# Partition sums of the attention by transposes and a VectorE sum in three of four turns

## The chip, the cores and the metric

The kernel runs on the 8 NeuronCores of one Trainium2 chip. The batch of 32 is split over the cores, so each core works on four samples, and the cores share nothing. The time is device time of the slowest core, in microseconds; the median of the runs counts. A profile shows one execution, taken on the slowest core.

## The reference, cut to what matters

Two layers, each behind a layer norm and a ReLU. The first is an attention whose scores are `q[n] + k[m]` behind a leaky ReLU, with a softmax over the last axis; the second mixes two kernels from Gram matrices.

```python
q = jnp.einsum('c,bcn->bn', wq, x)
k = jnp.einsum('c,bcn->bn', wk, x)
scores = q[:, None, :] + k[:, :, None]
scores = jnp.where(scores > 0, scores, NEG_SLOPE * scores)
att = jax.nn.softmax(scores, axis=-1)
agg = jnp.einsum('bcn,bmn->bcm', x, att)
out = jnp.einsum('oc,bcm->bom', wm, agg) + bm[None, :, None]
...
h = jnp.maximum(_layernorm(x, axis=-1), 0.0)
x = x + _L0_gnn_ref(h, L0_gnn_wq, L0_gnn_wk, adj, L0_gnn_bm)
h = jnp.maximum(_layernorm(x, axis=-1), 0.0)
x = x + _L1_gnn_ref(h, adj, L1_gnn_W_lang, L1_gnn_W_grav, L1_gnn_W_V, L1_gnn_W_O, L1_gnn_gate_logit, L1_gnn_log_sigma)
```

A sample is 256 x 512 (rows `c`, nodes `n`). The softmax needs, for each of 512 nodes `m`, the sum of 512 exponentials over `n`. How this sum is formed is what the change is about.

## The kernel before

Each engine has its own instruction list, written out by hand, and the engines meet only by semaphores. The work goes in turns t = 0 to 5. In turn t the first layer of sample `a = t`, the products of the second layer of sample `b = t - 1` and the last mixing of sample `k = t - 2` run side by side; in turns 1 to 3 samples a and b are both present, in turns 2 and 3 all three. Products are made three times, from a high and a low part of each fp32 operand (lines 246 to 248); in PSUM there are eight banks of 512 fp32 columns.

The unnormalised attention `att` lies with n on the partitions in four tiles: partition p of tile d is node n = 128 d + p, and the 512 columns are m. VectorE makes it in `attention` (L893) and adds the four tiles in `attention_sum` (L902, L904, L906) into `att_sum`, 128 x 512. What is left is a sum over the 128 partitions, and its inverse, spread over all partitions, must come out as the tile `inv_sum`, which scales the messages in `scale_messages` (L876).

- TensorE, `sum_attention` (L1193 to L1197): for each of the four blocks of 128 columns, a block of `att_sum` is the weights and a column of ones the moving operand. The fp32 product gives one column of bank 3, the sums of 128 nodes on 128 partitions. The trace has two records for each of the four fp32 products, so eight passes a turn.
- VectorE, `invert_sums` (L910, L911): waits for `sum_cols_ready`, takes the reciprocal of the four columns into `inv_cols`, 128 x 4.
- TensorE, after a wait for `inv_cols_made` (L1404): `spread` (L1405) turns each column, broadcast along 128 columns, into a block of bank 3, so that bank 3 holds all 512 inverses on every partition.
- ScalarE, `inverse_rows` (L626): copies bank 3 to `inv_sum`.

`spread`, `turn_y`, `turn_nodes` and `turn_kernel` all use the helper `turned` (L1059), a TensorE transpose against the identity.

On TensorE the order in turns 1 to 3 is: four pairs of high products of the messages for the first half of the tiles (`high_messages`, L1206 and L1207), `sum_attention`, the other high products, low products (`low_messages`, L1215), the spread, the other low products, then `y_product` (L1177, L1178) and the rest of the second layer with `turn_y`, `mixed_nodes`, `turn_nodes` (the normalised nodes of sample a) and the spread of `cols`. In turn 3 a `z_product` stands ahead of `y_product`.

On VectorE the order around `invert_sums` in turns 1 to 3 is: `attention_sum`, a low part `z_low`, the two low parts of the attention (`attention_low`), another `z_low` (not in turn 3), the residual of sample k (`add_residual`, L768, turns 2 and 3), `invert_sums`, then `norm_low` of the next sample (h_lo by L241, turns 1 and 2), in turn 1 two low parts of folded weights (`wvo_lo`), then the wait for `inv_sum`, the messages, the residual x2 (L980), the statistics (L678), the normalised nodes (L1002). Turn 0 has its own order of the same parts. SP loads the next sample but one when `x2_made` of both row tiles is there.

Of the kernel before, what the change touches and what calls it, by code (L numbers as in the profile page):

```python
# [18 lines left out]
P = 128  # L19
# [5 lines left out]
AX_X = mybir.AxisListType.X  # L25
# [6 lines left out]
def program(nc, x, adj, adj_t, small_in, w_lang_t, w_grav_t, w_fold, out):  # L32
# [4 lines left out]
    DT = D // P  # L37
    assert C == 2 * P and D == 4 * P and B % 2 == 0 and B >= 4

    with ExitStack() as ctx:  # L40
        def sb(name, shape, dt=F32):
            return ctx.enter_context(nc.sbuf_tensor(name, shape, dt))

        def sem(name):
            return ctx.enter_context(nc.semaphore(name))
# [45 lines left out]
        att_hi = sb("att_hi", [P, DT, D], F32R)  # L91
        att_lo = sb("att_lo", [P, DT, D], F32R)
        att_sum = sb("att_sum", [P, D])
        inv_cols = sb("inv_cols", [P, DT])
        inv_sum = sb("inv_sum", [P, D])
        msg = sb("msg", [P, CT, D])
# [24 lines left out]
        bank = ctx.enter_context(nc.psum_tensor("bank", [P, 8, 512], F32))  # L121
# [67 lines left out]
        att_summed = sem("att_summed")  # L189
        half_summed = sem("half_summed")  # L190
        sum_cols_ready = sem("sum_cols_ready")
        inv_cols_made = sem("inv_cols_made")
        inv_rows_ready = sem("inv_rows_ready")
        inv_sum_made = sem("inv_sum_made")
# [479 lines left out]
        def _(dve):  # L674
# [96 lines left out]
            for t in range(TURNS):  # L771
                has_k, has_b, has_a, has_n = which(t)
                a, b, k, n = t, t - 1, t - 2, t + 1
                k_count, b_count, a_count = t - 1, t, t + 1
# [132 lines left out]

                def invert_sums():

                    dve.wait_ge(sum_cols_ready, a_count)  # L910
                    nc.vector.reciprocal(inv_cols[:], bank[:, 3, 0:DT]).then_inc(inv_cols_made, 1)  # L911

                def mixed_low(b, ct):
                    dve.wait_ge(u_hi_made[ct], b + 1)
# [31 lines left out]
                if has_a:  # L946
                    attention_low(0)
                    if t == 0:
                        invert_sums()
                    attention_low(1)  # L950
# [4 lines left out]
                if has_a and t > 0:  # L955
                    invert_sums()
# [100 lines left out]
        def _(pe):  # L1057
            def turned(dst, src, done=None):
                last = nc.tensor.transpose(dst, src, ident[:])  # L1059
                if done is not None:  # L1060
                    last.then_inc(done, 1)
# [82 lines left out]
            for t in range(TURNS):  # L1144
                has_k, has_b, has_a, has_n = which(t)
                a, b, k = t, t - 1, t - 2
                k_count, b_count, a_count = t - 1, t, t + 1
# [43 lines left out]
                def sum_attention():  # L1191

                    pe.wait_ge(att_summed, a_count)  # L1193
                    for n in range(DT):
                        last = nc.tensor.matmul(bank[:, 3, n:n + 1], att_sum[:, n * P:(n + 1) * P], ones_col,  # L1195
                                                start=True, stop=True)
                    last.then_inc(sum_cols_ready, 1)  # L1197
# [103 lines left out]
                if t == 0:  # L1301
# [8 lines left out]
                    high_messages(0, 1)  # L1310
                    high_messages(1, 0)
                    sum_attention()
                    high_messages(1, 1)
                    low_messages(0, 0)
# [74 lines left out]
                if has_a and t > 0:  # L1389

                    if has_b:
                        pe.wait_ge(z_split[0][1], b_count)
                    if has_k:
                        pe.wait_ge(kt_split, k_count)
                    high_messages(0, 0)
                    high_messages(1, 0)
                    sum_attention()
                    if has_b:
                        pe.wait_ge(z_split[0][0], b_count)
                    high_messages(0, 1)  # L1400
                    high_messages(1, 1)
                    low_messages(0, 0)
                    low_messages(0, 1)
                    pe.wait_ge(inv_cols_made, a_count)  # L1404
                    spread(bank[:, 3, :], inv_cols, inv_rows_ready)  # L1405
                    low_messages(1, 0)
                    low_messages(1, 1)
# [98 lines left out]
```

## Time and profile before

| | |
|---|---|
| Median of 3 runs | 173.68 us (173.44 to 177.04) |
| The profiled execution | 174.16 us |
| Span of its slowest core (core 4), first to last instruction | 172.1 us |
| Spans of the eight cores | 170.3 to 172.1 us |
| Granted TensorE clock, every core | 1.00 of full speed |
| TensorE, VectorE, ScalarE busy | 96%, 79%, 51% of the span |

The time of the execution is 2.06 us above the span. In the profile PE is TensorE's matmul, PEld its weight load, DVE VectorE, ACT ScalarE, POOL GpSimd, SP the queue that issues the transfers; L1195 is line 1195 of the kernel. A matmul's own duration is longer than its step in a stream, because matmuls overlap: what one costs is read from start to start. A line of the timeline may merge several neighbours of a kind (x4), and in brackets it names the idle time of the engine just before and the instruction that ended it.

### The profile page before, as it was taken

To read this page: it belongs to the slowest core of one execution; us is meant where nothing else is said; L and a number is where in the kernel's file an instruction comes from. 1 tells how busy PE (TensorE), PEld (TensorE's weight loads), DVE (VectorE), ACT (ScalarE), POOL (GpSimd) and SP (SyncE) were. 2 spreads that over 40 slices of the span, in tenths; PEclk is the share of its full clock that TensorE was granted. 3 is DMA by queue.
4 is the path that set the end of the run, shared out by engine and by line. 5 is a ranking of instruction groups with operands and counts; after the bars stand their busy time and mean duration, and the time that the engine had idled before them with its cause. 6 is when DMAs were issued, how large, how long until landed. Compare 5 with 4: busy or idle time off the path is not lost.

```text
span 172.1 us, 2888 instructions; the slowest of 8 cores (170.3 to 172.1 us)
## 1 busy us (share of the span) xinstructions
PE 164.5 (96%) x1100; PEld 148.9 (86%) x1100; DVE 135.7 (79%) x334; ACT 87.6 (51%) x153; POOL 22.2 (13%) x40
## 2 busy tenths in 40 slices
PE   6679999999999999999999999999999999999992
PEld 6677788899988989999889889998899899997771
DVE  0589999699999997899956949969539996338982
ACT  3179828787993514467915144556063344442410
POOL 1301445160040040003000400000001300002000
PEclk9999999999999999999999999999999999999999
DMA  6797620920000030000020000000200000000024
GB/s 134 216 302 255 162 94 2 212 92 6 0 0 0 8 118 0 0 4 0 0 122 6 0 0 0 4 0 0 89 37 0 0 0 6 0 0 0 0 89 159
DMA packets 3325, 9.10 MB, mean 53 GB/s; under 512 B 496, under 2 KB 752, under 8 KB 3312
## 3 DMA queue, kind: packets, MB, share of 16 engines
q1 hardware_dynamic: 3168, 8.91, 17.1%
q8 instruction: 9, 0.15, 0.4%
q14 instruction: 4, 0.03, 0.1%
q10 hardware_dynamic: 144, 0.00, 0.0%
HBM read 6.82 MB, written 2.10 MB: 52 GB/s over the span
## 4 chain that ended last, share of the span: by engine, by line
PE 87%; DVE 4%; DMA 4%; ACT 1%; issue 1%; SPq 0%; POOL 0%; DVEq 0%
PE bank L246 16%; PE bank L248 16%; PE bank L247 16%; PE bank L1059 9%; PE bank L1206 5%; PE bank L1178 4%; PE bank L1177 4%; PE bank L1207 4%; PE bank L1215 4%; DMA inv_sum<-in_adj_t 4%; PE bank L1195 2%; PE bank L1229 1%; PE bank L1073 1%; DVE stats L678 1%; PE bank L1082 1%; PE bank L1084 1%
## 5 line engine op out<-in xcount | busy, mean ns | idle before, releaser
L246 PE MATMUL bank<-ht_hi,w_lo 128*128 128x256 f32 x120 | 34.2, 285 | 0.0
L248 PE MATMUL bank<-ht_hi,w_hi 128*128 128x256 f32 x120 | 33.7, 281 | 0.0
L247 PE MATMUL bank<-ht_lo,w_hi 128*128 128x256 f32 x120 | 33.6, 280 | 0.0
L247 PEld LDWEIGHTS bank<-ht_lo,w_hi 128*128 128x128 f32 x120 | 22.6, 189 | 0.1
L246 PEld LDWEIGHTS bank<-ht_hi,w_lo 128*128 128x128 f32 x120 | 22.6, 188 | 0.1
L248 PEld LDWEIGHTS bank<-ht_hi,w_hi 128*128 128x128 f32 x120 | 22.6, 188 | 0.0
L1178 PE MATMUL bank<-z_half,z_hi 128*128 128x256 f32 x64 | 15.5, 283 | 0.0
L1177 PE MATMUL bank<-z_hi,z_lo 128*128 128x256 f32 x64 | 15.5, 283 | 0.0
L241 DVE TENSOR_TENSOR z_lo<-bank,z_hi 128x512 fp32r<-128x512 f32 x16 | 10.9, 684 | 4.7 <-ACT z_hi L527 4.7
L246 PE MATMUL bank<-wvo_hi,ht_lo 128*128 128x512 f32 x32 | 13.6, 424 | 0.0
L387 POOL TENSOR_TENSOR rstd<-var,minus_half 128x2 f32<-128x2 f32 x7 | 5.2, 743 | 64.6 <-DVE var L992 64.3
L1206 PE MATMUL bank<-att_hi,ah_lo 128*128 128x512 f32 x32 | 13.0, 406 | 0.1
L248 PE MATMUL bank<-wvo_hi,ht_hi 128*128 128x512 f32 x32 | 12.7, 395 | 0.0
L247 PE MATMUL bank<-wvo_lo,ht_hi 128*128 128x512 f32 x32 | 12.6, 394 | 0.0
L1207 PE MATMUL bank<-att_hi,ah_hi 128*128 128x512 f32 x32 | 12.6, 393 | 0.0
L527 ACT ACTIVATE z_hi<-bank 128x512 fp32r<-128x512 f32 x16 | 9.4, 587 | 6.1 <-PE bank L248 6.1
L1177 PEld LDWEIGHTS bank<-z_hi,z_lo 128*128 128x128 f32 x64 | 12.2, 191 | 0.1
L1178 PEld LDWEIGHTS bank<-z_half,z_hi 128*128 128x128 f32 x64 | 12.3, 191 | 0.1
L497 ACT ACTIVATE u_hi<-bank 128x512 fp32r<-128x512 f32 x6 | 3.6, 599 | 14.9 <-PE bank L248 14.9
L531 ACT ACTIVATE z_half<-z_hi 128x512 fp32r<-128x512 f32 x16 | 10.1, 634 | 0.5
L876 DVE TENSOR_TENSOR msg<-bank,inv_sum 128x512 f32<-128x512 f32 x8 | 5.2, 686 | 6.3 <-ACT inv_sum L626 6.1
L588 ACT ACTIVATE att_hi<-att 128x1024 fp32r<-128x1024 f32 x8 | 8.1, 1055 | 3.4 <-DVE att L893 3.4
(186 smaller groups left out, 415.0 us busy)
## 6 DMA issues: line engine op xcount, KB each, us to landing
xs<-in_x SPq DMA_DIRECT2D x3, 512.0 KB, 6.6
y_gram<-in_w_fold SPq DMA_DIRECT2D x2, 512.0 KB, 9.4
y_gram<-in_w_lang_t SPq DMA_DIRECT2D x2, 512.0 KB, 5.1
out_x<-x SPq DMA_DIRECT2D x2, 512.0 KB, 2.7
out_x<-x SPq DMA_DIRECT2D x3, 256.0 KB, 2.8
xs<-in_x SPq DMA_DIRECT2D x2, 256.0 KB, 3.2
lang_grav<-in_w_fold SPq DMA_DIRECT2D x1, 512.0 KB, 10.5
x<-in_w_fold SPq DMA_DIRECT2D x1, 512.0 KB, 11.3
```

What stands on the lines that cost most here:

```text
L241: nc.vector.tensor_tensor(lo, full, hi.bitcast(F32), ALU.subtract).then_inc(done, 1)
L246: nc.tensor.matmul(dst, lhs_lo, rhs_hi, start=(begins and n == 0), stop=False)
L247: nc.tensor.matmul(dst, lhs_hi, rhs_lo, start=False, stop=False)
L248: last = nc.tensor.matmul(dst, lhs_hi, rhs_hi, start=False, stop=(ends and n == len(pairs) - 1))
L527: nc.scalar.activation(z_hi[:, w, rows, :], bank[:, 4 + 2 * w + h, :].rearrange("p (t c) -> p t c", t=2), ACT.Copy).then_inc(z_hi_made[w][ ...
L531: nc.scalar.activation(z_half[:, w, rows, :], z_hi[:, w, rows, :].bitcast(F32), ACT.Copy, scale=0.5).then_inc(z_half_made[w][h], 1)
L588: nc.scalar.activation(att_hi[:, 2 * h:2 * h + 2, :], att[:, 2 * h:2 * h + 2, :], ACT.Copy).then_inc(att_hi_made[h], 1)
L1059: last = nc.tensor.transpose(dst, src, ident[:])
L1177: nc.tensor.matmul(dst, z_lo[:, w, e, nodes], z_hi[:, w, e, :], start=n == 0, stop=False)
L1178: last = nc.tensor.matmul(dst, z_hi[:, w, e, nodes], z_half[:, w, e, :], start=False, stop=n == DT - 1)
L1206: nc.tensor.matmul(dst, ah_lo[:, n, outs], att_hi[:, n, :], start=n == 0, stop=False)
L1207: nc.tensor.matmul(dst, ah_hi[:, n, outs], att_hi[:, n, :], start=False, stop=False)
```

## The change

In turn 0 all stays. In turns 1 to 3 `sum_attention` transposes the four blocks of `att_sum` into the four blocks of bank 3, so that the nodes m lie on the partitions and the 128 partial sums of each lie along the columns. `invert_sums` waits for the last of the four (`sum_turned`), sums each block of bank 3 along its columns on VectorE into the new tile `sum_cols`, 128 x 4, waits for that, and takes the reciprocal from there. The semaphore `sum_cols_ready` is used in turn 0 alone. Order and place of all other instructions stay.

```diff
+        sum_cols = sb("sum_cols", [P, DT])
...
+        sum_turned = sem("sum_turned")
+        sum_cols_made = sem("sum_cols_made")
...
                 def invert_sums():
 
-                    dve.wait_ge(sum_cols_ready, a_count)
-                    nc.vector.reciprocal(inv_cols[:], bank[:, 3, 0:DT]).then_inc(inv_cols_made, 1)
+                    if a == 0:
+                        dve.wait_ge(sum_cols_ready, 1)
+                    else:
+                        dve.wait_ge(sum_turned, a)
+                        nc.vector.reduce_sum(sum_cols[:], bank[:, 3, :].rearrange("p (n m) -> p n m", n=DT),
+                                             AX_X).then_inc(sum_cols_made, 1)
+                        dve.wait_ge(sum_cols_made, a)
+                    nc.vector.reciprocal(inv_cols[:], bank[:, 3, 0:DT] if a == 0 else sum_cols[:]).then_inc(
+                        inv_cols_made, 1)
...
                 def sum_attention():
 
                     pe.wait_ge(att_summed, a_count)
+                    if a > 0:
+                        for n in range(DT):
+                            turned(bank[:, 3, n * P:(n + 1) * P], att_sum[:, n * P:(n + 1) * P],
+                                   sum_turned if n == DT - 1 else None)
+                        return
                     for n in range(DT):
                         last = nc.tensor.matmul(bank[:, 3, n:n + 1], att_sum[:, n * P:(n + 1) * P], ones_col,
                                                 start=True, stop=True)
```

## Rows read from the trace of the kernel before

**Rows 1.** The page: busy us (share of the span) xinstructions; granted clock by slices.
```profile
PE 164.5 (96%) x1100; PEld 148.9 (86%) x1100; DVE 135.7 (79%) x334; ACT 87.6 (51%) x153; POOL 22.2 (13%) x40
...
PEclk9999999999999999999999999999999999999999
```

**Rows 2.** The page: the chain that ended last, share of the span by engine.
```profile
PE 87%; DVE 4%; DMA 4%; ACT 1%; issue 1%; SPq 0%; POOL 0%; DVEq 0%
```

**Rows 3.** Timeline, turns 2 and 3: start, us, engine, line, operation, out<-in, count, [idle before].
```profile
87.32 0.18 DVE L911 RECIPROCAL inv_cols<-bank 128x4 f32<-128x4 f32 x1 [0.22 <-PE bank L1195]
...
89.77 0.58 PEld L1059 LDWEIGHTS bank<-ident,inv_cols 128*128 128x128 f32 x4
...
122.88 0.17 DVE L911 RECIPROCAL inv_cols<-bank 128x4 f32<-128x4 f32 x1
...
124.79 0.58 PEld L1059 LDWEIGHTS bank<-ident,inv_cols 128*128 128x128 f32 x4
```

**Rows 4.** Timeline, turn 1, around the reciprocal and the spread.
```profile
52.64 0.17 DVE L911 RECIPROCAL inv_cols<-bank 128x4 f32<-128x4 f32 x1
...
53.31 0.58 PEld L1059 LDWEIGHTS bank<-ident,inv_cols 128*128 128x128 f32 x4
53.53 0.60 PE L1059 MATMUL bank<-ident,inv_cols 128*128 128x128 f32 x4
```

**Rows 5.** Timeline of TensorE, turn 2, around the eight passes.
```profile
86.10 0.40 PE L1207 MATMUL bank<-att_hi,ah_hi 128*128 128x512 f32 x1
86.34 0.95 PE L1195 MATMUL bank<-ones_col,att_sum 128*128 128x1 f32 x8
...
87.46 0.39 PE L1207 MATMUL bank<-att_hi,ah_hi 128*128 128x512 f32 x1
87.69 0.40 PE L1206 MATMUL bank<-att_hi,ah_lo 128*128 128x512 f32 x1
```

**Rows 6.** Timeline of TensorE, turn 2, around the four transposes of `turn_y`.
```profile
94.94 0.28 PE L1177 MATMUL bank<-z_hi,z_lo 128*128 128x256 f32 x1
95.06 0.28 PE L1178 MATMUL bank<-z_half,z_hi 128*128 128x256 f32 x1
95.19 0.60 PE L1059 MATMUL bank<-ident,y_gram 128*128 128x128 f32 x4
...
95.86 0.39 PE L247 MATMUL bank<-wvo_lo,ht_hi 128*128 128x512 f32 x1
```

**Rows 7.** Groups by line and shape: count | busy us, mean ns | idle before <-releaser.
```profile
L876 DVE TENSOR_TENSOR msg<-bank,inv_sum 128x512 f32<-128x512 f32 x8 | 5.2, 686 | 6.3 <-ACT inv_sum L626 6.1 <-PE bank L1215 0.2
...
L1059 PE MATMUL bank<-ident,y_gram 128*128 128x128 f32 x32 | 4.8, 272 | 0.0
...
L241 DVE TENSOR_TENSOR w_lo<-lang_grav,w_hi 128x1024 fp32r<-128x1024 f32 x1 | 1.2, 1219 | 0.0
...
L850 DVE TENSOR_REDUCE q_max<-bank 128x1 f32<-128x128 f32 x4 | 1.2, 289 | 0.6 <-PE bank L1059 0.5
```

**Rows 8.** Timeline, turn 0: VectorE's last sums and the passes that wait for them.
```profile
20.09 0.68 DVE L904 TENSOR_TENSOR inv_sum<-att 128x512 f32<-128x512 f32 x1
...
20.81 0.69 DVE L906 TENSOR_TENSOR att_sum<-att_sum,inv_sum 128x512 f32<-128x512 f32 x1
...
21.56 0.97 PEld L1195 LDWEIGHTS bank<-ones_col,att_sum 128*128 128x128 f32 x8 [0.20 <-DVE att_sum L906]
21.62 0.99 PE L1195 MATMUL bank<-ones_col,att_sum 128*128 128x1 f32 x8
```

**Rows 9.** Waits: us in total, times, longest us.
```profile
DVE msg L876 <- ACT inv_sum L626: 6.1, 2, 3.2
```

**Rows 10.** Timeline, end of turn 1: normalised nodes, their transposes, VectorE's next wait.
```profile
61.95 1.00 DVE L1002 TENSOR_SCALAR att<-x,mv,rstd 128x512 f32<-128x512 f32 x2
...
64.97 1.02 PEld L1059 LDWEIGHTS bank<-ident,att 128*128 128x128 f32 x8
...
66.02 0.69 DVE L241 TENSOR_TENSOR u_lo<-bank,u_hi 128x512 fp32r<-128x512 f32 x1 [1.07 <-ACT u_hi L497]
```

## Prediction, made before the changed kernel was run

> **What bounds the kernel now.** I read the page first. TensorE is busy for 96% of the span, VectorE for 79%, and the granted clock is full in every slice [rows 1]. The chain that ended last runs through TensorE for 87% of its length and through VectorE for 4% [rows 2]. So a microsecond taken from TensorE in the middle of the program is a microsecond of the end, and VectorE sets the end only where TensorE has to wait for it. The change takes work from TensorE and gives work to VectorE, so the next view is the timeline, engine against engine, around the four calls of sum_attention: which of the two comes last to the transposes that spread `inv_cols` (I call them the spread; they stand behind the wait for `inv_cols_made`).
>
> In turn 2 (and alike in turn 3) TensorE is far behind VectorE there: the reciprocal starts at 87.32 us and the weight load of the spread at 89.77 [rows 3]. In turn 1 they are close: VectorE starts the reciprocal at 52.64 and ends it at 52.81, and the weight load of the spread starts at 53.31 [rows 4]. VectorE doesn't wait for TensorE there: the row notes no idle time before the reciprocal, so VectorE reaches it at 52.64 whatever TensorE does. This is the place that decides.
>
> **What is removed from TensorE.** In turn 2 the last matmul before the sums starts at 86.10, the eight passes of L1195 follow at 86.34, and the second matmul behind them starts at 87.46 [rows 5]: 1.36 us. Without the passes these two steps would take 2 x 0.23 us (87.69 - 87.46). The eight passes therefore cost 0.90 us a turn. Turn 3 shows the same starts, 35.02 us later, and turn 1 the same distance.
>
> **What is added to TensorE.** Four transposes of a 128x512 fp32 tile in SBUF into one bank stand in the trace already: the ones of `turn_y`. The matmul before them starts at 95.06, the second one behind them at 95.86 [rows 6]: 0.80 us, of which 0.12 (95.06 - 94.94) and 0.23 would pass without them. They cost 0.45 us. They are four records, one for each transpose, where the four old matmuls left eight, so fp32 data doesn't make a second pass here. TensorE gains 0.90 - 0.45 = 0.45 us a turn, 1.35 in three turns, if nothing makes it wait. The other end for the price is four transposes that don't overlap, at the mean of one row, 272 ns [rows 7]: 1.09 us. I take 0.45, since the nearest rows show a group of four with its neighbours.
>
> The Trainium skill speaks against transposes: "TensorE: Matmul & The Clock Gate", section "Part 4: PE-mode transpose", gives some 275 ns for one in a kernel's context. The rows have 272 ns for one too, but starts some 0.11 us apart, so by the trace four cost 0.45 us; by the page's figure taken as a cost each, an estimate, four would cost 1.1 us.
>
> **What is added to VectorE.** One sum of 512 fp32 elements from PSUM into four columns. No such row exists. The nearest is the maximum of q_max, a TENSOR_REDUCE of 128 elements from PSUM: 289 ns. What an element more costs is read from two-input operations: 686 ns for 512 and 1219 ns for 1024, so 533 / 512 = 1.04 ns [rows 7]. Then 512 elements take 289 + 384 x 1.04 = 0.69 us, as much as the two-input operation of that size. Bounds: 0.29 us below (q_max itself, a quarter of the elements), and above 1.22 us, the row of 1024 elements (as if each took two steps) [rows 7]. I take 0.69. A dependent instruction on VectorE starts about 0.04 us after the one it waits for has ended (20.09 + 0.68 = 20.77 to 20.81, [rows 8]), so the reciprocal moves back by 0.69 + 0.04 = 0.73 us, and all that is queued behind it on VectorE too: `norm_low` (h_lo), in turn 1 two splits of the folded weight, and scale_messages, for which ScalarE and then the layer norm wait. The reciprocal now reads SBUF in place of PSUM; I leave it at its 0.17 us, since four elements are nearly all fixed cost.
>
> The Trainium skill also warns of this operation: "VectorE: DVE Perf Modes", section "Rules for kernel authors", calls tensor_reduce the slowest one and expects its base rate. The 1.04 ns an element of the rows agree with a base rate, and the sum stands.
>
> **Turn 2.** VectorE comes free of the add of the residual 0.22 us before the reciprocal's 87.32, at 87.10; the transposes end before that, since the passes, which take 0.45 us more, released the reciprocal at 87.32. The sum runs to about 87.79, the reciprocal from 87.83 to 88.01. TensorE comes to the spread at 89.77 - 0.45 = 89.32 [rows 3]. 1.3 us are left, no wait. VectorE's delay of 0.7 us is hidden by its idle time before the messages, for which it waits for the spread's copy: 6.1 us in two waits, the longer one 3.2 [rows 9]. Gain 0.45 us.
>
> **Turn 3.** The reciprocal starts at 122.88, after the residual; it becomes 123.61 and ends at 123.78, and a release reaches TensorE some 0.06 us later (VectorE's sum ends at 20.81 + 0.69 = 21.50, L1195's load starts at 21.56 [rows 8]): 123.84. TensorE comes at 124.79 - 0.45 = 124.34 [rows 3]. 0.5 us are left. VectorE then sits idle until the spread is copied, the other of the two waits. Gain 0.45 us. From here on everything waits on TensorE again, so the end moves with it.
>
> **Turn 1.** VectorE: sum 52.64 to 53.33, reciprocal 53.37 to 53.54, release at TensorE 53.60. TensorE would come at 53.31 - 0.45 = 52.86, so it waits 0.74 us. What this costs against before is less, because a load that isn't held up runs 0.22 us ahead of its matmul (53.31 and 53.53, [rows 4]) and one that was waited for runs 0.06 ahead (21.56 and 21.62, [rows 8]): the first transpose moves from 53.53 to 53.66, 0.13 us later. I take 0.15 us lost, a trifle more for a group whose loads all start behind a wait. Bounds: with a sum of 0.29 us, 0.25 gained; with 1.22 us, 0.68 lost, and then 0.03 in turn 3.
>
> VectorE's own delay of 0.73 us in turn 1 goes on to the messages, the statistics and the normalised nodes. L1002 ends at 62.95, so 63.68; the transposes that read it load at 64.97, so 1.3 us are left there. At 66.02 VectorE waits 1.07 us for a copy that follows TensorE [rows 10], which takes up the rest. If that cover were gone, 0.73 in place of 0.15 would reach the end. No DMA is added; the load of x behind `x2_made` is issued by SP 0.73 us later, and its data are first read by norm_stats in turn 2, behind all of the products that open that turn.
>
> **Sum.** -0.45 - 0.45 + 0.15 = -0.75 us. The profiled execution took 174.16 us (span 172.1 and 2.06 around it), so 173.41; its time lies 0.48 above the median of the runs shown, 173.68, which gives 172.93.
>
> **The rivals.**
> *A cheaper sum (chance 0.08).* At 0.29 us turn 1 gains 0.25: -1.15 us, 172.5. For it, q_max's row; against it, that every 512-element row reading PSUM takes 0.68 us or more. The full 1.35 is out: even before, the reciprocal ended at 52.81, and 52.86 leaves no room for a sum.
> *VectorE takes it back (0.20).* Either the sum takes 1.22 us (-0.90 + 0.68 + 0.03 = -0.19), or the 0.73 us of turn 1 reaches TensorE whole (-0.17): 173.5, no change one could see. For it, that VectorE is continuously busy around turn 1's reciprocal; against it, the 1.07 us of idle time at 66.02.
> *Slower: transposes that don't overlap (0.05).* At 0.272 us each a group costs 1.09 in place of 0.90: +0.19 in turns 2 and 3, and in turn 1 TensorE arrives at 53.50, still ahead of VectorE, so +0.15: +0.53 us, 174.2. It decides from 0.83 us a group on. Against it: [rows 6].
> The figure of 275 ns in the Trainium skill ("TensorE: Matmul & The Clock Gate", "Part 4: PE-mode transpose") would mean this case, if it were a cost; the trace doesn't bear that out.
> *Slower: a lower clock (0.03).* Four transposes more and a hole of 0.74 us could let the granted clock fall from its level of 2.4 GHz to 1.2; from 0.75 us of TensorE work at half speed on, the gain is gone; 1.5 us of it give +0.75, 174.4. Against it: all 40 slices have 9 tenths or more of the clock [rows 1], among them the first ones, in which TensorE runs nothing but the 34 transposes of the warm-up and then waits for loads.
>
> **How the numbers follow.** The forecast, a gain of 0.5 to 1.0 us with turns 2 and 3 whole and turn 1 a small loss, has 0.64: 172.9, its own range 172.7 to 173.2. The range reaches over the cheaper sum (172.5) and the one that VectorE takes back (173.5), widened by the 0.2 to 0.5 us by which the executions shown lie apart: 172.2 to 174.0. All cases lie within 2% (3.5 us, about what a measurement of this kernel can tell from no change); the rests are for what I don't see: faster 0.01, same 0.96, slower 0.03.
>
> **What would show it.** In the profile after: the transposes in place of L1195 in turns 1 to 3, with 0.80 us from the matmul before them to the second one behind; a TENSOR_REDUCE of 128x512 into four columns of about 0.69 us; in turn 1 an idle stretch of TensorE of 0.5 to 0.8 us before the spread, released by the reciprocal, and none in turns 2 and 3; VectorE's wait at 66.02 shrunk by some 0.6 us. I'm wrong if TensorE waits in turn 2 or 3 as well, if the reduce takes over 1.3 us, if the normalised nodes of turn 1 become late for their transposes, or if a slice shows a clock below 1.00.

## The result, and the profile after

The changed kernel takes 172.6 us (median of 20 runs) against 174.12 us for the kernel before beside it (20 runs). The medians stand over all runs and differ by 1.5 us; over the fast runs alone the ratio is 0.9897, 95% interval 0.9874 to 0.9920, so about 1.8 us less. That is within 2%, and the forecast of 172.9 us lies near it, but the gain is more than twice the 0.75 us of the sum. Most of this section and the next is about that difference.

The page of after is that of core 0, whose span of 171.0 us is the longest; the median of the eight spans is 169.05 us, before 171.05. Core 0 is longest because of its start: ScalarE waits 2.1 us there for a load of the folded weights (third fence), ahead of all that the change touches. The page's busy times, granted clock and chain answer to [rows 1, 2]:

```profile
PE 161.7 (95%) x1088; PEld 146.0 (85%) x1088; DVE 137.9 (81%) x337; ACT 87.6 (51%) x153; POOL 22.2 (13%) x40
...
PEclk9999999999999999999999999999999999999999
...
PE 71%; DVE 16%; DMA 7%; issue 1%; SPq 1%; ACT 1%; POOL 0%; DVEq 0%
```

TensorE is busy 2.8 us less, though 12 instructions fewer account for only part of that; VectorE has three instructions and 2.2 us more. The chain of core 0 runs through VectorE for 16%; new in it, against core 4 before, is VectorE's work from 40 to 55 us, up to the sum and reciprocal of turn 1. The groups by line of core 4 (the core of the rows before), which answer to [rows 7]:

```profile
L879 DVE TENSOR_TENSOR msg<-bank,inv_sum 128x512 f32<-128x512 f32 x8 | 5.2, 686 | 3.6 <-ACT inv_sum L629 3.4
...
L917 DVE TENSOR_REDUCE sum_cols<-bank 128x4 f32<-128x512 f32 x3 | 2.0, 678 | 0.0
...
L1069 PE MATMUL bank<-ident,att_sum 128*128 128x128 f32 x12 | 1.8, 272 | 0.0
```

The wait on core 0 that made its start late:

```profile
ACT z_hi L477 <- DMA lang_grav<-in_w_fold: 2.1, 1, 2.1
```

The timeline of core 4, around the transposes of turn 2 and the spread of turns 1, 2 and 3; it answers to [rows 3 to 5] and [rows 10]:

```profile
53.73 0.68 DVE L917 TENSOR_REDUCE sum_cols<-bank 128x4 f32<-128x512 f32 x1
54.44 0.18 DVE L920 RECIPROCAL inv_cols<-sum_cols 128x4 f32<-128x4 f32 x1
54.67 0.41 PEld L1069 LDWEIGHTS bank<-ident,inv_cols 128*128 128x128 f32 x4 [1.13 <-DVE inv_cols L920]
54.67 0.65 PE L1069 MATMUL bank<-ident,inv_cols 128*128 128x128 f32 x4 [0.71 <-DVE inv_cols L920]
...
67.14 0.69 DVE L244 TENSOR_TENSOR u_lo<-bank,u_hi 128x512 fp32r<-128x512 f32 x1 [0.39 <-ACT u_hi L500]
...
86.88 0.39 PE L1222 MATMUL bank<-att_hi,ah_hi 128*128 128x512 f32 x1
87.12 0.60 PE L1069 MATMUL bank<-ident,att_sum 128*128 128x128 f32 x4
87.47 0.48 PE L1221 MATMUL bank<-att_hi,ah_lo 128*128 128x512 f32 x1
87.78 0.40 PE L1222 MATMUL bank<-att_hi,ah_hi 128*128 128x512 f32 x1
88.01 0.68 DVE L917 TENSOR_REDUCE sum_cols<-bank 128x4 f32<-128x512 f32 x1
88.72 0.18 DVE L920 RECIPROCAL inv_cols<-sum_cols 128x4 f32<-128x4 f32 x1
...
90.10 0.58 PEld L1069 LDWEIGHTS bank<-ident,inv_cols 128*128 128x128 f32 x4
...
123.72 0.18 DVE L920 RECIPROCAL inv_cols<-sum_cols 128x4 f32<-128x4 f32 x1
...
124.34 0.58 PEld L1069 LDWEIGHTS bank<-ident,inv_cols 128*128 128x128 f32 x4
```

In turn 1 TensorE waits for the reciprocal, 0.71 us; in turns 2 and 3 its load comes 1.20 and 0.44 us after the reciprocal has ended, and there is no wait. This is what the prediction said. What it did not say is in rows that the change does not touch. In turn 4 the 60 matmuls of `z_product` run without a break: no sample is left for the attention. First and last of the 60, timeline of core 4, first before, then after:

```profile
138.02 0.28 PE L246 MATMUL bank<-ht_hi,w_lo 128*128 128x256 f32 x1
...
145.02 0.28 PE L248 MATMUL bank<-ht_hi,w_hi 128*128 128x256 f32 x1
```

```profile
137.51 0.28 PE L249 MATMUL bank<-ht_hi,w_lo 128*128 128x256 f32 x1
...
144.20 0.28 PE L251 MATMUL bank<-ht_hi,w_hi 128*128 128x256 f32 x1
```

Before, 7.00 us for 59 steps, 118.7 ns each; after, 6.69 us, 113.4 ns each, on every core. The instructions are the same and none of them waits. Over all turns, the 371 steps from one such matmul directly to the next have a median of 118 ns before and 114 after (core 4; means 119.9 and 116.5).

### The profile page after: what moved, and what is told of

The parts are those of the page before. It is cut to its first block, busy times and chain, and to the rows that moved or that the text cites. A ratio compares the mean times of both kernels' runs of the same rounds, so it can differ in the third digit from the quotient of the medians.

```text
span 171.0 us, 2867 instructions; the slowest of 8 cores (168.0 to 171.0 us)
## 1 busy us (share of the span) xinstructions
PE 161.7 (95%) x1088; PEld 146.0 (85%) x1088; DVE 137.9 (81%) x337; ACT 87.6 (51%) x153; POOL 22.2 (13%) x40
## 4 chain that ended last, share of the span: by engine, by line
PE 71%; DVE 16%; DMA 7%; issue 1%; SPq 1%; ACT 1%; POOL 0%; DVEq 0%
PE bank L249 13%; PE bank L251 13%; PE bank L250 13%; PE bank L1069 9%; DMA lang_grav<-in_w_fold 7%; PE bank L1188 4%; PE bank L1187 4%; PE bank L1230 4%; PE bank L1221 3%; PE bank L1222 3%; DVE z_lo L244 2%; DVE stats L681 2%; DVE att_lo L244 1%; DVE att L896 1%; PE bank L1083 1%
## 5 line engine op out<-in xcount | busy, mean ns | idle before, releaser
L244 DVE TENSOR_TENSOR att_lo<-att,att_hi 128x1024 fp32r<-128x1024 f32 x8 | 9.5, 1215 | 0.0
```

Source lines behind the costliest of these rows:

```text
L244: nc.vector.tensor_tensor(lo, full, hi.bitcast(F32), ALU.subtract).then_inc(done, 1)
```

## The experiments

**Theories.** *Own work:* the gain is what the change does, and the terms of the sum are too small. *Placement:* the new tile `sum_cols` (16 bytes a partition, which take a place of 32) stands ahead of `inv_cols`, so that all the later tiles lie 32 bytes further on, `ht_hi` and `ht_lo` among them; `w_hi` and `w_lo` lie ahead of it and stay. This makes the z products quicker, with or without the change's own work.

To keep the differing starts of the cores out, the table has stretches, medians over the eight cores from start times in the traces. "Stretch" runs from the copy of `inv_sum` in turn 0 to the first transpose of the last `turn_kernel`; in each kernel the cores lie within 0.15 us of one another. "Turn" runs from `spread_q` (the transpose of `q_part` early in a turn) to the copy of `inv_sum`, "between" from the copy of turn 1 to `spread_q` of turn 2.

| kernel | turn 1 | between | turn 2 | turn 3 | stretch |
|---|---|---|---|---|---|
| before | 15.24 | 18.04 | 18.42 | 16.98 | 139.10 |
| after | 15.35 | 17.89 | 17.72 | 16.36 | 137.02 |
| sum_last | 15.34 | 18.06 | 17.94 | 16.54 | 138.33 |
| pad_only | 14.92 | 17.86 | 18.19 | 16.82 | 137.46 |
| turn1_old | 14.92 | 17.88 | 17.72 | 16.36 | 136.58 |
| turn1_early | 14.43 | 18.64 | 17.72 | 16.36 | 136.83 |
| early_copy0 | 14.44 | 18.14 | 17.72 | 16.36 | 136.37 |
| sum_twice | 16.07 | 17.89 | 17.72 | 16.54 | 137.93 |

**pad_only: the placement without the change.** The kernel before with an unused tile.

```diff
+        pad = sb("pad", [P, DT])
         inv_cols = sb("inv_cols", [P, DT])
```

> The kernel before with one unused tile of 128x4 fp32 at the place in SBUF where the change puts sum_cols, so that every tile from inv_cols on lies 32 bytes further, as in the changed kernel. Theory A (addresses): the starts of the z products step by 114 ns in place of 118, and the median span of the cores falls by 1.1 to 1.4 us, to about 169.8 (ratio about 0.993). Theory B (the speed of the stream comes from the passes that are gone): the step stays 118 ns, the median span 171.0, ratio 1.000.

171.9 us, ratio 0.9904 (0.9883 to 0.9925). The stretch falls by 1.64 us and the 60 matmuls of turn 4 take 6.69 us; first and last of them, timeline of core 4:

```profile
136.29 0.28 PE L247 MATMUL bank<-ht_hi,w_lo 128*128 128x256 f32 x1
...
142.98 0.28 PE L249 MATMUL bank<-ht_hi,w_hi 128*128 128x256 f32 x1
```

A tile that no instruction reads or writes gives most of the measured gain. By means on core 4, an estimate, the z products are worth 371 x 3.4 ns = 1.3 us of it, and the 85 steps of `mixed_nodes`, which also read ht, 85 x 3.4 ns = 0.3 us.

**sum_last: the change without the placement.** The changed kernel with the new tile behind all the others, so that no tile moves.

```diff
-        sum_cols = sb("sum_cols", [P, DT])
         inv_cols = sb("inv_cols", [P, DT])
...
         kt_lo = sb("kt_lo", [P, CT, C], F32R)
+        sum_cols = sb("sum_cols", [P, DT])
```

> The changed kernel with sum_cols allocated last, so that every other tile lies where it lay before. Theory A: the z products step by 118 ns, turns 2 and 3 gain 0.45 us each, turn 1 loses 0.1 to 0.15, the median span falls by 0.7 to 0.9 us to about 170.2 (ratio about 0.995 to 0.996). Theory B: 114 ns and a median span of 169.1, as in the changed kernel (ratio about 0.990).

173.0 us, ratio 0.9981 (0.9956 to 1.0006): by the whole time it can't be told from no change. By the stretch it gains 0.77 us, in turn 1 a loss of 0.10, in turn 2 a gain of 0.48, in turn 3 of 0.44. The 60 matmuls of turn 4 take 7.01 us. Turn 1, timeline of core 4:

```profile
51.85 0.18 DVE L920 RECIPROCAL inv_cols<-sum_cols 128x4 f32<-128x4 f32 x1
52.08 0.41 PEld L1069 LDWEIGHTS bank<-ident,inv_cols 128*128 128x128 f32 x4 [0.78 <-DVE inv_cols L920]
52.08 0.65 PE L1069 MATMUL bank<-ident,inv_cols 128*128 128x128 f32 x4 [0.36 <-DVE inv_cols L920]
```

**turn1_old: the eight passes kept in turn 1.** The changed kernel with the transposes in turns 2 and 3 only; VectorE's part (`invert_sums`) follows suit and is left out of the cut.

```diff
...
-                    if a > 0:
+                    if a > 1:
                         for n in range(DT):
                             turned(bank[:, 3, n * P:(n + 1) * P], att_sum[:, n * P:(n + 1) * P],
```

> The changed kernel with the eight passes kept in turn 1 (transposes in turns 2 and 3 alone). If the wait in turn 1 costs a little more than the transposes save there: no idle stretch of TensorE before the spread of turn 1, median span 0.1 to 0.15 us below the changed kernel's 169.1. If the delay of VectorE costs more than TensorE's wait shows: 0.3 us or more below. If turn 1 gains as the others do: 0.3 to 0.45 us above.

171.44 us, ratio 0.9893 (0.9857 to 0.9928); the stretch is 0.44 us under that of after, all of it in turn 1 (14.92 in place of 15.35). So in the changed kernel turn 1 costs 0.43 us, not the 0.10 of sum_last. The quicker z products bring TensorE 0.32 us earlier to the spread (turn 1 of pad_only against before), where it must now wait for a VectorE that comes no earlier: it gets nothing of them in this turn.

**turn1_early: the reciprocal of turn 1 one step earlier on VectorE**, between the two calls of `attention_low`.

```diff
                     attention_low(0)
-                    if t == 0:
+                    if t < 2:
                         invert_sums()
...
-                if has_a and t > 0:
+                if has_a and t > 1:
                     invert_sums()
```

> The changed kernel with invert_sums of turn 1 moved on VectorE from behind the z_low that follows attention_low(1) to between attention_low(0) and attention_low(1). VectorE then ends the reciprocal at about 51.9 us of core 4's clock in the profile of before, ahead of TensorE. If the order on VectorE alone makes turn 1's loss: no wait before the spread in turn 1, and the median span 0.5 to 0.6 us below the changed kernel's 169.1. If something else holds turn 1 (the delay of all of VectorE's later work by 0.7 us): no gain, 169.0 to 169.2.

171.79 us, ratio 0.9888 (0.9859 to 0.9916). Turn 1 falls to 14.43 us, 0.49 under turn1_old, but "between" rises by 0.76. Timeline of core 4:

```profile
50.09 0.18 DVE L920 RECIPROCAL inv_cols<-sum_cols 128x4 f32<-128x4 f32 x1
...
50.97 0.58 PEld L1069 LDWEIGHTS bank<-ident,inv_cols 128*128 128x128 f32 x4
...
54.41 1.29 DVE L879 TENSOR_TENSOR msg<-bank,inv_sum 128x512 f32<-128x512 f32 x2
...
55.14 1.34 ACT L644 ACTIVATE msg<-msg,small 128x512 f32<-128x512 f32 x2 [2.71 <-DVE msg L879]
...
56.38 1.06 ACT L547 ACTIVATE y_gram<-bank 128x512 f32<-128x512 f32 x2
57.07 0.42 PEld L1069 LDWEIGHTS bank<-ident,y_gram 128*128 128x128 f32 x4 [0.74 <-issue]
57.10 0.63 PE L1069 MATMUL bank<-ident,y_gram 128*128 128x128 f32 x4 [0.56 <-ACT y_gram L547]
```

TensorE no longer waits at the spread, but at `turn_y`: the copy of y (L547) stands on ScalarE behind the two relus of the messages (L644), which wait 2.71 us for VectorE's messages. VectorE had only changed the order of its work, and its load reached TensorE by way of ScalarE's queue.

**early_copy0: the copy of y(0) ahead of the relus**, in turn 1, on top of turn1_early.

```diff
                     for ct in range(CT):
+                        if t == 1 and ct == 0:
+                            copy_y(0)
                         act.wait_ge(msg_scaled[ct], a_count)
...
-                if has_b:
+                if has_b and t != 1:
                     copy_y(0)
```

> turn1_early with one more thing moved: in turn 1 ScalarE copies y(0) ahead of the two relus of the messages, not behind them. Theory (turn1_early's 0.6 us in turn 1 came back as a wait of TensorE for this copy, which stood behind relus that waited for VectorE): the y products of path 0 end about 54.4 us into that span and the first relu starts at 55.1, so the copy fits ahead of it; TensorE's wait of 0.56 to 0.74 us at turn_y(0) goes, inv_sum copy to spread of cols in turn 1 falls from 12.58 to 11.8 to 12.0 us, and the stretch from the inv_sum copy of turn 0 to the last turn_kernel from 136.8 to 136.1 to 136.3, the time to about 171.2. Rival: VectorE's lateness reaches TensorE by another way too (the norm and turn_nodes behind u_lo): the wait moves to turn_nodes and the stretch stays at 136.7 or so.

171.21 us, ratio 0.9830 (0.9793 to 0.9868), a gain between 1.3 and 2.1%. Its stretch and that of early_pad, below, are the shortest here. "Between" falls from 18.64 to 18.14, the stretch to 136.37. Expected were 136.1 to 136.3, so it falls just short, and 0.26 us are still above the 17.88 of turn1_old. Timeline of core 4:

```profile
54.52 0.60 ACT L547 ACTIVATE y_gram<-bank 128x512 f32<-128x512 f32 x1 [2.23 <-PE bank L1190]
55.02 1.34 ACT L646 ACTIVATE msg<-msg,small 128x512 f32<-128x512 f32 x2
...
56.24 0.60 PE L1071 MATMUL bank<-ident,y_gram 128*128 128x128 f32 x4
...
63.32 1.28 DVE L244 TENSOR_TENSOR u_lo<-bank,u_hi 128x512 fp32r<-128x512 f32 x2
...
64.12 0.19 PEld L249 LDWEIGHTS bank<-adj_t_hi,h_lo 128*128 128x128 f32 x1 [0.27 <-issue]
```

The wait at `turn_y` is gone. A new one of 0.27 us stands at the first features of turn 2. In the code TensorE waits there for `u_split[0]`, the first of the two u_lo (the low parts of the result of `mixed_nodes`), which VectorE ends at about 64.0; the profile names no releaser, so this is read from the order, not shown. VectorE itself has no idle time left before u_lo, where it had 0.39 us in after.

**sum_twice: VectorE's sum done twice** in turns 1 to 3.

```diff
                         nc.vector.reduce_sum(sum_cols[:], bank[:, 3, :].rearrange("p (n m) -> p n m", n=DT),
                                              AX_X).then_inc(sum_cols_made, 1)
-                        dve.wait_ge(sum_cols_made, a)
+                        dve.wait_ge(sum_cols_made, 2 * a - 1)
+                        nc.vector.reduce_sum(sum_cols[:], bank[:, 3, :].rearrange("p (n m) -> p n m", n=DT),
+                                             AX_X).then_inc(sum_cols_made, 1)
+                        dve.wait_ge(sum_cols_made, 2 * a)
```

> The changed kernel with VectorE's sum over the transposes done twice in turns 1 to 3: 0.68 us of VectorE more in each, the same result. Theory (the sum stands on the path in turn 1 only, where the spread load starts 0.23 us after the reciprocal; in turn 2 there are 1.38 us and in turn 3 0.61 us from reciprocal to load, of which 0.23 is the least): turn 1 (spread_q to inv_sum copy) longer by 0.65 to 0.7, turn 2 by nothing, turn 3 by about 0.3; stretch from the inv_sum copy of turn 0 to the last turn_kernel 137.0 to about 138.0. Rival, VectorE's share (81%) makes it the bound in every turn: each turn longer by 0.6 to 0.7, stretch about 139.0. Rival, TensorE sets all three: no change, 137.0.

172.71 us; the stretch is 137.93, 0.91 above after: 0.72 in turn 1, nothing in turn 2, 0.18 in turn 3. The weight loads of the spread on core 4 (timeline):

```profile
53.49 0.41 PEld L1072 LDWEIGHTS bank<-ident,inv_cols 128*128 128x128 f32 x4 [1.84 <-DVE inv_cols L923]
...
123.52 0.41 PEld L1072 LDWEIGHTS bank<-ident,inv_cols 128*128 128x128 f32 x4 [0.38 <-DVE inv_cols L923]
```

The turns differ as the theory said: only turn 1 pays the whole price, turn 3 less than the 0.3 us expected, and VectorE's share of 81% alone says nothing.

**Which tile's place counts.** Five kernels, each the kernel before with unused tiles of 16 bytes (32 with the rest of their place) or, in pad_64, of 64 bytes:

```diff
@@ pad_64 @@
+        pad = sb("pad", [P, 16])
         inv_cols = sb("inv_cols", [P, DT])
@@ pad_ht @@
+        pad = sb("pad", [P, DT])
         ht_hi = sb("ht_hi", [P, 2, DT, C], F32R)
         ht_lo = sb("ht_lo", [P, 2, DT, C], F32R)
+        pad2 = sb("pad2", [P, DT])
         z_hi = sb("z_hi", [P, 2, DT, C], F32R)
@@ pad_z @@
+        pad = sb("pad", [P, DT])
         z_hi = sb("z_hi", [P, 2, DT, C], F32R)
@@ pad_w @@
+        pad = sb("pad", [P, DT])
         w_hi = sb("w_hi", [P, 2, DT, D], F32R)
@@ pad_w_ht @@
+        pad = sb("pad", [P, DT])
         w_hi = sb("w_hi", [P, 2, DT, D], F32R)
...
+        pad2 = sb("pad2", [P, DT])
         ht_hi = sb("ht_hi", [P, 2, DT, C], F32R)
```

> The kernel before, with an unused tile of 64 bytes a partition ahead of inv_cols in place of the 16 bytes (a place of 32) of pad_only. The stepped quantity is the distance from one start to the next of the matmuls that multiply w_hi/w_lo with ht_hi/ht_lo (z_product): 118 ns before, 114 ns in the changed kernel and in pad_only. Theory of placement (the place of the later tiles within 64 bytes counts, w being 32 off): a shift by 64 puts every later tile where it was within 64 bytes, so the step stays 118 ns and the stretch from the inv_sum copy of turn 0 to the last turn_kernel 139.1 us, the time that of before, about 173.6. Rival, the moved code or the mere distance between tiles counts (any shift helps): 114 ns, stretch 137.4, about 171.9.

> The kernel before, with ht_hi and ht_lo alone 32 bytes on (a second unused tile behind them makes the shift of z_hi and all later tiles 64 bytes; inv_cols, inv_sum, msg unmoved). Theory that the place of the moving operand ht of the z products sets their step: 114 ns, and most of the 1.7 us of pad_only: stretch about 137.4 to 137.9, time about 172. Rival, another tile that pad_only moved counts (inv_sum, msg, z, y_gram, lang_grav, kt, by contention of the other engines): 118 ns, stretch 139.1, time 173.6.

> The kernel before, with z_hi, z_lo, z_half, y_gram, lang_grav, u and kt 32 bytes on, ht_hi and ht_lo unmoved. Theory that ht's place sets the step: z products stay at 118 ns, stretch about 139.1, time about 173.6. Rival, the place of what ScalarE and VectorE write or what the later products read counts: step 114 ns and stretch near 137.4, time about 172.

> The kernel before, with an unused tile of 16 bytes ahead of w_hi: w_hi, w_lo, wvo_hi, wvo_lo and everything behind them, ht_hi and ht_lo too, lie 32 bytes on. If ht's place alone counts (absolute, within 64 bytes): z products step 114 ns, stretch about 137.4, time about 172. If how w and ht lie to each other counts (both off by 32 in pad_only, one of them off before): 118 ns again, stretch about 139.1, time about 173.6. mixed_nodes, which multiplies ht (weights) with wvo (moving), has its first at 238 ns before and 232 in pad_only, and tells the same of that pair: here 232 by the first, 238 by the second.

> The kernel before with two unused tiles of 16 bytes, one ahead of w_hi and one ahead of ht_hi: w moves by 32 bytes, ht by 64. It fills the fourth place of a square: with w and ht as they lay before the z step was 118 ns; with ht alone moved by 32, 114; with w and ht both moved by 32, 118. If it counts how far apart w and ht lie (an odd multiple of 32 bytes before, a multiple of 64 in pad_ht): here they are a multiple of 64 apart again, so 114 ns, stretch from the inv_sum copy of turn 0 to the last turn_kernel about 137.4 to 137.8, time about 172. If each tile's own place counts (both 32 bytes off a multiple of 64 needed): 118 ns, stretch about 139.1, time about 173.8.

| kernel | w moved | ht moved | ht against w | 59 steps, turn 4 | stretch | time |
|---|---|---|---|---|---|---|
| before | 0 | 0 | 0 | 7.00 | 139.10 | |
| pad_64 | 0 | 64 | 64 | 6.98 | 139.07 | 174.62 |
| pad_z | 0 | 0 | 0 | 7.01 | 139.15 | 174.25 |
| pad_w | 32 | 32 | 0 | 6.93 | 139.03 | 174.85 |
| pad_ht | 0 | 32 | 32 | 6.69 | 137.80 | 172.66 |
| pad_w_ht | 32 | 64 | 32 | 6.69 | 137.57 | 172.37 |
| pad_only | 0 | 32 | 32 | 6.69 | 137.46 | 171.9 |

(Bytes moved on a partition; us. The time of pad_w is that of its profiled execution, the times of pad_ht and pad_w_ht are medians of two; the argument rests on the steps, which in each kernel are alike on all eight cores, to 0.01 us for the 59.) First and last of the 60 matmuls of turn 4 on core 4, pad_w and then pad_w_ht:

```profile
136.57 0.28 PE L247 MATMUL bank<-ht_hi,w_lo 128*128 128x256 f32 x1
...
143.49 0.28 PE L249 MATMUL bank<-ht_hi,w_hi 128*128 128x256 f32 x1
```

```profile
136.06 0.28 PE L248 MATMUL bank<-ht_hi,w_lo 128*128 128x256 f32 x1
...
142.75 0.28 PE L250 MATMUL bank<-ht_hi,w_hi 128*128 128x256 f32 x1
```

The step is short wherever ht has moved by 32 bytes against w, and only there: not where both moved together (pad_w), not where other tiles moved (pad_z), not by 64 (pad_64), and it does not matter where w itself lies (pad_w_ht). In the allocation before, ht_hi begins 121504 bytes of a partition behind w_hi, by the sizes of the tiles between them; that is 32 more than a multiple of 64. A further 32 makes it 121536, an odd multiple of 64 (1899 x 64). An even multiple was not tried with this pair. `mixed_nodes`, which multiplies ht and wvo (wvo lies right behind w and moves with it), says the same: the step from the first to the second of its three products has a median of 238 ns in before and in pad_w, 236 in pad_z and 235 in pad_64, and of 232 in pad_only, pad_ht and pad_w_ht (core 4). The instructions are no cause: none of the six pad kernels has one more or less than the kernel before.

**early_pad: the same for the y products.** early_copy0 with a tile of 64 bytes between z_hi and z_lo.

```diff
+        pad = sb("pad", [P, 16])
         z_lo = sb("z_lo", [P, 2, DT, C], F32R)
```

> early_copy0 with an unused tile of 64 bytes between z_hi and z_lo, so that the y products' operands (z_lo with z_hi, z_hi with z_half) lie 64 bytes further apart, as w and ht came to lie an odd multiple of 64 apart in pad_only and pad_ht. Their step was 120 ns in every kernel so far, though z_hi, z_lo and z_half lie whole multiples of 8192 bytes apart. If an offset of an odd multiple of 64 is what makes a step quick: y step about 116 ns, 128 matmuls by 4 ns, 0.4 us of the three turns less at most. If the y products have another limit, or only the 32 counts: 120 ns, no change against early_copy0.

171.16 us against the 171.21 of early_copy0, stretch 136.39 against 136.37: no change. One of the two steps of the y products fell from 120 to 115.5 ns (median of core 4) and the other stayed at 120; the z products became 0.8 ns longer in the mean (116.3 to 117.1, core 4). z_hi, z_lo and z_half lay even multiples of 64 apart all along, and their step was 120 ns; so a multiple of 64 alone is not what makes a step short. The operands of each y matmul now lie an odd multiple apart, as w and ht do, and only one step of two fell: the rule for y stays open.

## Why the prediction was right, and where its reason was not

**TensorE's gain of 0.45 us a turn: right.** From the matmul before to the second one behind there were 1.36 us [rows 5], and there are 0.90 (86.88 to 87.78): 0.46 less. The 0.80 us that I named as the sign was a slip: it is the distance of [rows 6], with a neighbour of 0.12 us; here both neighbours take 0.23. With that, the four transposes cost 0.90 - 2 x 0.23 = 0.44 us, where I had 0.45. On "Part 4: PE-mode transpose" in "TensorE: Matmul & The Clock Gate" of the Trainium skill, which gives some 275 ns for one: the row has 272 ns, and the four took 0.44 us together, so it is the length of one and not the cost of one more.

**VectorE's sum of 0.69 us: right.** The rows have 678 ns on core 4. "VectorE: DVE Perf Modes", section "Rules for kernel authors", of the Trainium skill calls tensor_reduce the slowest; here it was as quick as the two-input operation of the same 512 columns, 686 ns.

**Turns 2 and 3, a gain of 0.45 us each: right.** By sum_last 0.48 and 0.44. The slack after the reciprocal, 1.3 and 0.5 us by the prediction, was 1.20 and 0.44 in after, and sum_twice used it up in turn 3 only.

**Turn 1, a loss of 0.15 us: right for the kernel that I had in mind,** 0.10 by sum_last. In the changed kernel it is 0.43 (turn1_old), because of the term that I missed.

**VectorE's delay behind turn 1: right.** Its idle time before the second u_lo shrank from 1.07 us [rows 10] to 0.39, by 0.68 us (I said 0.6), and the "between" of sum_last is that of before, 18.06 against 18.04. turn1_early and early_copy0 show what happens when this cover is used up, by a TensorE that comes earlier: the delay comes back through ScalarE's queue.

**The sum: its terms make 0.75 us, and sum_last measures 0.77 us. The step that failed is the one in which I closed it.** I went through what the change removes, adds and moves, and took "Order and place of all other instructions stay" for the whole of the rest. The new tile moves every later tile by 32 bytes, which I put at nothing without a reason, and that is worth 1.64 us by pad_only, twice the work I had reckoned. Both together are 2.41 us; after has 2.08, and turn 1 accounts for the difference (0.43 lost in place of 0.10), in which TensorE gains by neither. That the forecast of 172.9 us came so near 172.6 is luck in part: the kernel before ran at 174.12 us beside it, 0.44 above the base of my sum, and nine executions of after have a core with a mean clock of 0.988 or 0.99 (below). As a gain, 0.75 was predicted and 1.8 us were measured.

**The rivals.** The cheaper sum and the one of 1.22 us fell with 678 ns, the transposes that don't overlap with 0.44 us a group. VectorE does take something back, in turn 1, but less than the 0.73 us of that rival.

**The clock.** My sign "a slice below 1.00" did come, and does not mean what I said it would. Core 4 of after, by stretches of 2 us (busy us of the engines, granted clock, share of the DMA engines, GB/s):

```profile
6.00:8.00 2.00, 0.87 (x8) 0.64 (x6) 1.63 (x6) 0.00 (x0) 1.17 (x2) 1.00 0.93 312
8.00:10.00 2.00, 0.51 (x4) 0.51 (x5) 1.20 (x3) 1.77 (x3) 0.00 (x0) 1.00 1.15 279
10.00:12.00 2.00, 1.96 (x13) 1.75 (x13) 2.00 (x5) 2.00 (x5) 0.00 (x0) 0.81 0.80 272
12.00:14.00 2.00, 2.00 (x12) 2.00 (x11) 0.68 (x2) 0.47 (x1) 0.00 (x0) 0.50 0.92 297
14.00:16.00 2.00, 2.00 (x9) 1.64 (x9) 1.57 (x7) 1.64 (x3) 0.00 (x0) 0.84 0.86 330
```

At 0.50 of 2.4 GHz the clock was at its lower level, 1.2 GHz, from 12 to 14 us. Ahead of that TensorE had 1.38 us of work in the 4 us from 6 to 10, in the loads of the start, and then worked with hardly a break, through the fall, until the clock was up again. The first transpose of the change comes at 50.6 us, and from 16 us on the clock is 1.00. In the profiled execution of before, core 4 had 1.66 us of work in the same 4 us and kept 1.00, so these rows do not show what makes it fall. The executions with such a core are the longer ones: nine of the 20 of after have a core with a mean clock of 0.988 or 0.99, and took 172.75 to 174.74 us; the ten in which every core has 0.995 or more took 171.20 to 172.45. The kernel before has it too: beside pad_64, in 7 of 15 executions, at 174.48 to 175.38 us. The stretches of the table begin behind it.

## What to carry to other kernels

A new tile in the middle of the allocation moves everything behind it. Before a small gain is put down to an edit, run the edit with its tile at the end, and its tile without the edit: that took two kernels here and turned most of a 1% gain into something else. When work goes from the bounding engine to another one, look call by call at which of them comes last: two of three calls gained their full 0.45 us, and the third lost. And if the engine that now comes last is relieved, follow its queue and those of the engines that wait for it; of the first two waits that appeared behind turn1_early, one was in ScalarE's order and the other, by the order of the code, in VectorE's next low parts.

## What the runs showed of the hardware that was not expected

The distance between the starts of two 128x256 matmuls depended on where their two operands lie to each other in SBUF: 117.4 to 118.8 ns with w and ht an odd multiple of 32 bytes apart (five kernels), 113.4 ns with an odd multiple of 64 (nine kernels; 60 in a row, on every core). It is not the whole condition. In turns 2 and 3 of all nine, after the `spread_q`, a stretch of 36 such matmuls stayed near 118 ns, while those before it ran at 113.4 and those behind it came down to that. In pad_ht the last 36 of turn 4 did so too, 4.21 us, where pad_only has 4.06. First and last of the 36 in turn 2 of pad_only, timeline of core 4:

```profile
71.17 0.36 PE L247 MATMUL bank<-ht_hi,w_lo 128*128 128x256 f32 x1
...
75.37 0.28 PE L249 MATMUL bank<-ht_hi,w_hi 128*128 128x256 f32 x1
```

That is 35 steps in 4.20 us: the first, beside the transpose, 201 ns, the others 117 to 119. And the y products stayed at 120 ns with an even multiple of 64; with an odd one, one of their two steps fell to 115.5. Nothing here shows the cause; what was at work beside those 36 was not varied.
